# Values and denominators of linear attention in joined matmuls, VectorE's long stages in parts, new engine orders

### Which function is being tuned?

```python
q = jax.nn.elu(q) + 1.0
k = jax.nn.elu(k) + 1.0
kv = jnp.einsum('bhld,bhle->bhde', k, v)
qkv_out = jnp.einsum('bhld,bhde->bhle', q, kv)
denom = jnp.einsum('bhld,bhd->bhl', q, k.sum(axis=2)) + DENOM_EPS
out = qkv_out / denom[..., None]
out = jnp.transpose(out, (0, 2, 1, 3)).reshape(B, L, D)
return residual + out @ Wout
...
x = _layernorm(x + _L0_attn_ref(...))
x = _layernorm(x + _L0_xattn_ref(...))
# router: sigmoid(x @ router_w.T), top 2 of 8, shares divided by their sum
h = jnp.square(jax.nn.relu(jnp.einsum('td,edw->tew', xf, W1e)))
y = jnp.einsum('tew,ewd->ted', h, W2e)
out = jnp.einsum('ted,te->td', y, combine)
x = _layernorm(x + out)
```

### What was edited?

Denominator columns stand next to the value columns in the matmul operand already; now one matmul takes all 136. Its results for (feature half, token tile) pairs lie three, three and two to a bank. VectorE's linear attention has three parts, one for a bank; attended has four (two of statistics, one of roots, one that applies them), project two, settle two, shares five, finish six. The first row's last expert sum is now taken within finish. The lists of the four engines are new in places. The core of the diff:

```diff
+FINISH_PARTS = 6
+OUT_PAIRS = [(c, i) for c in range(NC) for i in range(NT)]
+OUT_TILES = [OUT_PAIRS[n:n + 3] for n in range(0, len(OUT_PAIRS), 3)]
+OUT_COLS = P + HH
...
 def linear_out(b):                                    # TensorE
     emptied(pe, "sum", b, NC - 1)
     emptied(pe, "aq", b, NC - 1)
-    pt = claim("den", b)
-    for i in range(NT):
-        for c in range(NC):
-            ins = pe.matmul(pt[:, (NC * i + c) * HH:(NC * i + c + 1) * HH], QA[:, c, i * P:(i + 1) * P],
-                            KVS[:, c, P:P + HH], start=True, stop=True)
-    ins.then_inc(s["filled"], 1)
-    for g in range(2):
+    for g, pairs in enumerate(OUT_TILES):
         pt = claim("num", b, g)
-        for i in range(2 * g, 2 * g + 2):
-            for c in range(NC):
-                ins = pe.matmul(pt[:, (i % 2) * D + c * P:(i % 2) * D + (c + 1) * P],
-                                QA[:, c, i * P:(i + 1) * P], KVS[:, c, 0:P], start=True, stop=True)
+        for n, (c, i) in enumerate(pairs):
+            ins = pe.matmul(pt[:, n * OUT_COLS:(n + 1) * OUT_COLS], QA[:, c, i * P:(i + 1) * P],
+                            KVS[:, c, 0:OUT_COLS], start=True, stop=True)
         ins.then_inc(s["filled"], 1)
...
-def linear_out(b):                                    # VectorE
-    rl = m["rl"][:, :, :]
-    filled(dve, "den", b)
-    chain(dve.tensor_scalar(rl, bank("den", b)[:, 0:NT * H].rearrange("p (i h) -> p i h", i=NT),
-                            DEN_EPS, None, ALU.add))
-    dve.reciprocal(rl, rl).then_inc(s["dve_emptied"], 1)
-    emptied(dve, "den", b)
+def linear_out(b, part=None):
+    rl = m["rl"][:, :, :].rearrange("p i (c h) -> p (i c) h", c=NC)
...
-    for g in range(2):
+    for g in range(len(OUT_TILES)) if part is None else [part]:
         filled(dve, "num", b, g)
...
+        chain(dve.tensor_scalar(r, pt[:, :, P:OUT_COLS], DEN_EPS, None, ALU.add))
+        chain(dve.reciprocal(r, r))
+        dve.tensor_tensor(OT[:, first:first + n, :].rearrange("p a (h e) -> p a h e", e=HD),
+                          pt[:, :, 0:P].rearrange("p a (h e) -> p a h e", e=HD),
+                          r.unsqueeze(3).broadcast_to([P, n, HH, HD]),
+                          ALU.mult).then_inc(s["dve_emptied"], 1)
...
 def transposed(name, b):                              # TensorE
...
     for c in range(NC):
+        if name == "aoT":
+            emptied(pe, "num", b, (NT * (c + 1) - 1) // 3)
...
 def attended(b, part=None):                           # VectorE
...
-    statistics(b, rows)
-    normalise_rows(m["xr"], m["xr"], b, s["x1_ready"])
+    if part is None or part < 2:
+        statistics(b, rows, row_tiles(part))
+    if part is None or part == 2:
+        roots()
+    if part is None or part == 3:
+        apply_roots(m["xr"], m["xr"], b, s["x1_ready"])
...
 def finish(b, part):
-    if part == 0 and b == 0:
-        statistics(b, lambda i: (s["y_emptied"], y_read[E_ - 1, NT * b + i]))
-    elif part == 0:
-        statistics(b, lambda i: gather_rows(E_ - 1, b, i))
-    elif part == 1:
-        roots()
+    if part < 2:
+        statistics(b, lambda i: gather_rows(E_ - 1, b, i), row_tiles(part))
+    elif part < 4:
+        roots(part == 2, part == 3)
     else:
-        apply_roots(m["xr"], m["xr"], b, s["out_ready"])
+        apply_roots(m["xr"], m["xr"], b, s["out_ready"], row_tiles(part - 4))
...
 PE_ORDER, its head:
-keys 0 0, keys 0 1, turn x1T 0, query 0, kturn 0 0, kv 1 2, kv 1 3, kturn 0 1, qturn 0 0, qturn 0 1, qturn 0 2,
-qturn 0 3, maxima 0 0, maxima 0 1, q 1, sum 1, maxima 0 2, maxima 0 3, linear 1, context 1 0, qturn2 0 0, qturn2 0 1,
-turn aoT 1, qturn2 0 2, qturn2 0 3, attended 1, probs 0 0 0, keys 1 0, values 0 0 0, qturn 1 0, qturn 1 1, qturn 1 2,
+kv 1 2, keys 0 0, turn x1T 0, keys 0 1, query 0, kturn 0 0, kv 1 3, kturn 0 1, qturn 0 0, qturn 0 1, qturn 0 2,
+maxima 0 0, qturn 0 3, maxima 0 1, maxima 0 2, q 1, sum 1, maxima 0 3, qturn2 0 0, linear 1, qturn2 0 1, context 1 0,
+qturn2 0 2, turn aoT 1, qturn2 0 3, attended 1, probs 0 0 0, keys 1 0, values 0 0 0, qturn 1 0, qturn 1 1, qturn 1 2,
...
 DVE_ORDER, its head and its end:
-turn x1T 0, keys 0 0, keys 0 1, query 0, qstack 0, kv 1 2, kv 1 3, maxima 0 0, maxima 0 1, q 1, sum 1, maxima 0 2,
-maxima 0 3, linear 1, csplit 1 0, turn aoT 1, attended 1, keys 1 0, maxima 1 0, maxima 1 1, turn x1T 1, maxima 1 2,
+kv 1 2, turn x1T 0, keys 0 0, keys 0 1, query 0, qstack 0, kv 1 3, maxima 0 0, maxima 0 1, maxima 0 2, q 1, sum 1,
+maxima 0 3, linear 1 0, linear 1 1, linear 1 2, csplit 1 0, turn aoT 1, attended 1 0, attended 1 1, attended 1 2,
+attended 1 3, keys 1 0, maxima 1 0, maxima 1 1, turn x1T 1, maxima 1 2, keys 1 1, maxima 1 3, query 1, norm 0 0,
...
-turn x2T 0, experts 1, shares 0, norm 3 0, experts 2, norm 3 1, experts 3, turn oxT 1, experts 1, project 1,
-experts 5, settle 1, experts 4, turn x2T 1, experts 2, shares 1, experts 4"""
+shares 0 0, shares 0 1, shares 0 2, experts 2, shares 0 3, norm 3 0, shares 0 4, norm 3 1, experts 3, turn oxT 1,
+experts 1, project 1 0, project 1 1, experts 5, settle 1 0, settle 1 1, experts 4, turn x2T 1, experts 2, shares 1 0,
+shares 1 1, experts 4, shares 1 2, shares 1 3, shares 1 4"""
```

More of the change, by code:

```diff
@@ L97 @@
 PE_ORDER = """
-keys 0 0, keys 0 1, turn x1T 0, query 0, kturn 0 0, kv 1 2, kv 1 3, kturn 0 1, qturn 0 0, qturn 0 1, qturn 0 2,
-qturn 0 3, maxima 0 0, maxima 0 1, q 1, sum 1, maxima 0 2, maxima 0 3, linear 1, context 1 0, qturn2 0 0, qturn2 0 1,
-turn aoT 1, qturn2 0 2, qturn2 0 3, attended 1, probs 0 0 0, keys 1 0, values 0 0 0, qturn 1 0, qturn 1 1, qturn 1 2,
-qturn 1 3, maxima 1 0, probs 0 0 1, maxima 1 1, kturn 1 0, probs 0 1 0, qturn2 1 0, turn x1T 1, values 0 0 1,
-maxima 1 2, keys 1 1, qturn2 1 1, probs 0 1 1, values 0 1 0, qturn2 1 2, maxima 1 3, kturn 1 1, query 1, norm 0 0,
@@ new lines @@
+maxima 0 0, qturn 0 3, maxima 0 1, maxima 0 2, q 1, sum 1, maxima 0 3, qturn2 0 0, linear 1, qturn2 0 1, context 1 0,
+qturn2 0 2, turn aoT 1, qturn2 0 3, attended 1, probs 0 0 0, keys 1 0, values 0 0 0, qturn 1 0, qturn 1 1, qturn 1 2,
+qturn 1 3, maxima 1 0, kturn 1 0, probs 0 0 1, maxima 1 1, probs 0 1 0, turn x1T 1, values 0 0 1, maxima 1 2,
+qturn2 1 0, keys 1 1, qturn2 1 1, probs 0 1 1, values 0 1 0, maxima 1 3, query 1, norm 0 0, kturn 1 1, qturn2 1 2,
+qturn2 1 3, values 0 1 1, qturn 2 0, qturn 2 1, qturn 2 2, maxima 2 0, probs 1 0 0, norm 0 1, probs 1 0 1,
@@ L108 @@
+values 1 0 0, maxima 2 1, qturn2 2 0, qturn 2 3, probs 1 1 0, maxima 2 2, values 1 0 1, qturn2 2 1, probs 1 1 1,
+values 1 1 0, maxima 2 3, qturn2 2 2, qturn 3 0, qturn 3 1, values 1 1 1, qturn2 2 3, qturn 3 2, norm 1 0,
+probs 2 0 0, maxima 3 0, probs 2 0 1, norm 1 1, qturn 3 3, qturn2 3 0, maxima 3 1, values 2 0 0, turn oxT 0,
+probs 2 1 0, values 2 0 1, maxima 3 2, values 2 1 0, probs 2 1 1, qturn2 3 1, maxima 3 3, qturn2 3 2, project 0,
 qturn2 3 3, norm 2 0, probs 3 0 0, values 2 1 1, probs 3 0 1, values 3 0 0, norm 2 1, turn x2T 0, probs 3 1 0,
-values 3 0 1, route 0, experts 1, probs 3 1 1, values 3 1 0, experts 2, norm 3 0, values 3 1 1, norm 3 1, experts 3,
@@ L110 @@
-turn oxT 1, experts 2, project 1, experts 3, experts 6, turn x2T 1, route 1, experts 1, experts 4"""
+values 3 0 1, route 0, experts 1, probs 3 1 1, values 3 1 0, experts 2, values 3 1 1, norm 3 0, norm 3 1, experts 3,
+turn oxT 1, experts 2, project 1, experts 4, experts 5, turn x2T 1, experts 1, route 1, experts 4"""
 ACT_ORDER = """
-turn x1T 0, kturn 0 0, kv 1 2, kv 1 3, kturn 0 1, qturn 0 0, qturn 0 1, qturn 0 2, qturn 0 3, q 1, context 1 0,
-qturn2 0 0, qturn2 0 1, turn aoT 1, qturn2 0 2, qturn2 0 3, probs 0 0 0, qturn 1 0, qturn 1 1, qturn 1 2, qturn 1 3,
@@ L114 @@
[L114 to L118, removed]
@@ L119 @@
-norm 3 0, experts 2, norm 3 1, experts 3, turn oxT 1, experts 2, experts 4, experts 4, turn x2T 1, experts 2,
-route 1, experts 4"""
-DVE_ORDER = """
-turn x1T 0, keys 0 0, keys 0 1, query 0, qstack 0, kv 1 2, kv 1 3, maxima 0 0, maxima 0 1, q 1, sum 1, maxima 0 2,
-maxima 0 3, linear 1, csplit 1 0, turn aoT 1, attended 1, keys 1 0, maxima 1 0, maxima 1 1, turn x1T 1, maxima 1 2,
-keys 1 1, maxima 1 3, query 1, norm 0 0, maxima 2 0, norm 0 1, maxima 2 1, maxima 2 2, maxima 2 3, norm 1 0,
-maxima 3 0, norm 1 1, maxima 3 1, turn oxT 0, maxima 3 2, maxima 3 3, project 0, norm 2 0, settle 0, norm 2 1,
@@ L126 @@
-turn x2T 0, experts 1, shares 0, norm 3 0, experts 2, norm 3 1, experts 3, turn oxT 1, experts 1, project 1,
-experts 5, settle 1, experts 4, turn x2T 1, experts 2, shares 1, experts 4"""
+kv 1 2, turn x1T 0, kturn 0 0, kv 1 3, qturn 0 0, kturn 0 1, qturn 0 1, qturn 0 2, qturn 0 3, q 1, qturn2 0 0,
+qturn2 0 1, context 1 0, turn aoT 1, qturn2 0 2, qturn2 0 3, probs 0 0 0, qturn 1 0, qturn 1 1, qturn 1 2, qturn 1 3,
+kturn 1 0, probs 0 0 1, probs 0 1 0, turn x1T 1, qturn2 1 0, qturn2 1 1, probs 0 1 1, norm 0 0, kturn 1 1,
@@ new lines @@
+qturn2 1 2, qturn2 1 3, qturn 2 0, norm 0 1, qturn 2 1, qturn 2 2, probs 1 0 0, probs 1 0 1, qturn2 2 0, qturn 2 3,
```

(156 more changed lines are left out.)

2 lines of the change are left out of this document (removed).

### Where does the old version spend its time?

The page is one execution under the profiler, slowest core; times in us unless marked ns, Lnnn a source line. Parts: engine busy times, 40 slices in busy tenths (PEclk is TensorE's granted clock), DMA queues, the critical chain, the costliest instruction groups (busy, mean ns, idle before and its releaser), DMA issues.

```text
span 325.1 us, 5496 instructions
## 1 busy us (share of the span) xinstructions
PE 292.8 (90%) x1927; PEld 241.0 (74%) x1927; DVE 237.9 (73%) x595; ACT 150.6 (46%) x279; POOL 82.7 (25%) x111
## 2 busy tenths in 40 slices
PE   4999869998899898999999989999999999999780
PEld 4888658887577554655579878888898999998570
DVE  6877864986968497788479996766677576469746
ACT  3484216404665576676843343444344444444230
POOL 4034144000505899200000000552434432000000
PEclk9999978969969999799999978999999999999897
DMA  6960400000000044300000000112111000000102
GB/s 187 307 155 1 132 0 0 2 0 3 1 0 2 0 131 134 93 1 3 0 0 2 0 3 0 42 58 65 34 61 40 0 0 4 0 2 0 65 8 69
DMA packets 18868, 13.04 MB, mean 40 GB/s; under 512 B 3856, under 2 KB 18704, under 8 KB 18704
## 3 DMA queue, kind: packets, MB, share of 16 engines
q1 hardware_dynamic: 18832, 12.60, 13.7%
HBM read 11.54 MB, written 1.05 MB: 39 GB/s over the span
## 4 chain that ended last, share of the span: by engine, by line
PE 74%; DVE 17%; issue 4%; ACT 3%; POOL 2%; DVEq 0%; ACTq 0%; POOLq 0%
PE bank L1421 32%; PE bank L1710 22%; DVE mx L1247 5%; PE bank L1562 3%; PE bank L1438 3%; PE bank L1607 3%; PE bank L1625 2%; PE bank L1650 2%; PE bank L1484 2%; PE bank L1512 1%; DVE xr L1036 1%; PE bank L1477 1%; PE bank L1679 1%; DVE st L1008 1%; DVE xr L1339 1%
## 5 line engine op out<-in xcount | busy, mean ns | idle before, releaser
L942 ACT ACTIVATE xtf<-bank 128x512 f32<-128x512 f32 x48 | 28.8, 600 | 83.8 <-PE bank L1421 83.8
L1322 DVE TENSOR_TENSOR mterm<-xtf 128x512 f32<-128x512 f32 x48 | 35.6, 742 | 41.0 <-ACT xtf L942 40.9
L1247 DVE TENSOR_REDUCE mx<-bank 128x2 f32<-128x512 f32 x64 | 39.9, 683 | 11.0 <-PE bank L1607 10.8
L1710 PE MATMUL bank<-weH,qt 128*128 128x256 f32 x192 | 38.7, 284 | 1.0 <-DVE qt L1327 0.7
L1327 DVE TENSOR_TENSOR qt<-mterm,qt 128x512 fp32r<-128x512 f32 x48 | 34.6, 721 | 1.7
L1710 PEld LDWEIGHTS bank<-weH,qt 128*128 128x128 f32 x192 | 31.4, 190 | 3.3 <-DVE qt L1327 1.8
L705 POOL CAST weH<-raw 128x512 fp32r<-128x512 f32 x12 | 9.1, 759 | 87.1 <-PE bank L1710 87.1
L950 ACT ACTIVATE qt<-xtf 128x512 fp32r<-128x512 f32 x48 | 30.4, 632 | 1.5
L1339 DVE SCALAR_TENSOR_TENSOR xr<-bank,comb,xr 128x256 f32<-128x256 f32 x64 | 26.6, 474 | 1.1 <-PE bank L1710 1.1
L1710 PE MATMUL bank<-weL,qt 128*128 128x256 f32 x96 | 27.1, 282 | 0.0
L1421 PE MATMUL bank<-xtH,weH 128*128 128x512 f32 x48 | 19.8, 412 | 0.0
(11 more groups left out here) (233 smaller groups left out, 715.0 us busy)
## 6 DMA issues: line engine op xcount, KB each, us to landing
raw<-in_L_ffn_w SPq DMA_DIRECT2D x48, 128.0 KB, 2.2
xr<-in_x SPq DMA_DIRECT2D x8, 128.0 KB, 3.0
mterm<-in_mask_Bx1xSxS_bk SPq DMA_DIRECT2D x1, 1024.0 KB, 7.3
out<-xr SPq DMA_DIRECT2D x4, 256.0 KB, 2.2
raw<-in_L_attn_Wqkv SPq DMA_DIRECT2D x3, 256.0 KB, 3.8
cx<-in_ctx SPq DMA_DIRECT2D x2, 256.0 KB, 7.8
raw<-in_L_attn_Wout SPq DMA_DIRECT2D x1, 256.0 KB, 7.5
raw<-in_L_xattn_Wk SPq DMA_DIRECT2D x2, 128.0 KB, 6.2
```

The lines of the kernel that those rows point to most:

```text
L942: act.activation(HID[:, n % 2, :], bank("h", n)[:, :], ACT.Relu).then_inc(s["act_emptied"], 1)
L1247: dve.tensor_reduce(m["mx"][:, i, first:first + 3:2, 0], bank("smax", j, i, n)[:, :].rearrange("p (h k) -> p h k", h=2), AX.X, ALU.max).th ...
L1322: chain(dve.tensor_tensor(HLOW[:, n % 2, :], HID[:, n % 2, :], HID[:, n % 2, :], ALU.mult))
L1710: ins = pe.matmul(y, {"H": HHI, "L": HLO}[x_][:, n % 2, i * P:(i + 1) * P], expert_weights(y_, u)[:, D:2 * D], start=(k == 0 and p == 0 an ...
```

### What were the times without the change?

| what | before |
|---|---|
| median of three executions | 329.01 us |
| the profiled execution | 326.86 us |
| its span | 325.1 us |
| TensorE busy (matmul), 1927 instructions | 292.8 us, 90% |
| VectorE busy, 595 instructions | 237.9 us, 73% |
| ScalarE busy | 150.6 us, 46% |
| GpSimd busy | 82.7 us, 25% |
| mean granted TensorE clock | 0.94 |
| chain that ended last: TensorE, VectorE, issue | 74%, 17%, 4% |
| TensorE busy in 200 to 280 us | 80.0 of 80 us |
| TensorE busy, VectorE busy in 75 to 110 us | 31.28, 25.20 of 35 us |
| TensorE busy, VectorE busy in 110 to 150 us | 36.91, 33.04 of 40 us |
| TensorE busy in 311 to 325 us | 4.76 of 14 us |

### What happened to the run time?

The changed kernel takes 315.56 us (median of five, 315.08 to 317.82) against 329.01 us (median of five in the same comparison, 323.37 to 330.26). Executions of one kernel differ by some 2%, the longer ones mostly with a lower mean granted clock, and the ratios leave out those over 1.5% above the fastest of their kernel.

What follows compares the result with a forecast made beforehand. TensorE was taken as the bound, busy 292.8 of 325.1 us. Removed work net of VectorE's cost (2.4 us) plus new orders (1.5 us) gave 3.9 us off 329.01: 325 us, range 319 to 330 us.

Steps and rivals of the forecast that it cites:

- 2.4 for removed work: Linear attention of both batch rows: 1.8 + 1.1 - 0.5 = 2.4 us gained, the second row's gain counted half.
- The denominator matmuls go, 4.1 us off TensorE: Linear attention: separate denominator passes of 1.95 and 2.54 us go, wider value matmuls add 0.35 us; net 4.1 us.
- VectorE gives back 0.5 to 1 us per batch row, and half the second row's gain is lost: Linear attention: three chained additions and reciprocals delay the quotients' turns 0.5 to 1 us; keys' maxima halve the second row's gain.
- The new orders remove no work; the scattered TensorE waits are worth 1.5 us to them: Named TensorE waits outside the start: some 17 us, short and scattered, of which the new orders win 1.5 us.
- About 185 to 311 us is unbroken expert matmul that the change does not touch, and splitting the shares and the last normalisation removes no work, hence nothing: Late part, about 185 to 311 us: unbroken expert matmul, untouched; gains only before it and in the tail.
- The clock can make it slower: New wait places may put one or two more 20 us stretches at 0.83, 3.4 us each: 332 us; over 2% slower 0.06.
- The tail is unchanged: End of the kernel: the second row's final normalisation stays one serial piece, so nothing is gained there.

Runs made afterwards that it cites:

- both late edits undone: The changed kernel with the second row's routing ahead of the expert stage again and the last normalisation in three parts: 320.47 us.

### Why was the prediction right in its work and wrong in its time?

The main cause of the outcome: the lists of the engines were laid anew around TensorE's waits, in the late part too, where the forecast gave nothing. TensorE waits less in three places: between the first row's turn and its queries (1.62 us before, nothing over 0.25 us after), at the second row's routing (1.27 us, now at most 0.53) and near 303 us, for VectorE in its normalisation of the first row (2.21 us, now 1.58). In the profiled executions the clock fell behind the last two waits, at a cost of 3.4 and 1.7 us, and no longer does; for the first of the two the experiments show the link, for the other they leave it open. Between the two profiled executions 5.9 of 9.0 us lie in the late part, behind 153 us, where the change removes no work.

The forecast gave 3.9 us: 2.4 for removed work and 1.5 for the new orders. Measured are 13.4 us in the first comparison, and 12 us against the 25 executions of the kernel before in another. Part by part, joined matmuls alone gave 3.0 us, the new orders alone 4.7 us, and undoing the later routing and the six-part normalisation in the changed kernel cost 4.3 to 4.9 us. The kernel with all but those two took 320.47 us, 7.0 us under its own comparison, and the first two parts sum to 7.7: the other splits gave nothing that shows there.

A second account is by the clock. Over those 25 executions the median span is 325.7 us at a mean granted clock of 0.937; over the five of the changed kernel it is 313.7 us at 0.96. Clock times span is the span that the same execution would have at the full clock throughout: 304.7 and 300.7 us. So of 12.0 us, 4.0 are work and waits, and 8.0 go with the clock. Of the 8.0, the two late falls are 5.1 and one near 134 us, absent in the changed kernel, is 1.7; the rest isn't placed. That 4.0 is close to the forecast's 3.9 by luck: by the same account joined matmuls alone gave 0.6 us and the orders alone 3.4 to 4.3, by which kernel before they are set against. The split is an account, not a cause for each microsecond (time at the half clock in which TensorE idles costs nothing), and the clock of 0.96 is rounded to about half a per cent, 1 to 2 us.

- *The denominator matmuls go, 4.1 us off TensorE.* Right. The value and denominator lines had 10.3 us of busy time, the joined one 4.2. In the first row, at the full clock both times, 1.95 + 1.89 us became 2.12; the second row's part of the difference is also clock.
- *VectorE gives back 0.5 to 1 us per batch row, and half the second row's gain is lost.* Right in kind, somewhat small: TensorE stood 2.0 us for the quotients with the joined matmuls alone, and 0.7 us more for the context split behind them; the sum had taken off 0.5 us in all beside the halved gain. The forecast's net for this part was 2.4 us; with that part alone the kernel took 324.47 us against 327.51 (0.7%, interval 0.3 to 1.1%).
- *The new orders remove no work; the scattered TensorE waits are worth 1.5 us to them.* This is the first step that failed. With the orders alone the kernel took 322.23 us against 326.93: 4.7 us, 1.5%, interval 0.7 to 2.4%. The waits over a quarter of a microsecond, from 25 us on, sum to 16.4 us before and 12.5 us there. The largest that went is the 1.62 us between the first row's turn and its queries, a line of the chain that could have been priced from the order's diff: one stage of other work was moved into it.
- *About 185 to 311 us is unbroken expert matmul that the change does not touch, and splitting the shares and the last normalisation removes no work, hence nothing.* The second step that failed, and the larger. Only 198 to 303 us was unbroken. At its two ends the stretch held waits of 1.27 and 2.21 us and, behind them, 5.1 us lost to the clock, and the changed lists move the routing and cut the normalisation just there. Work wasn't the question, but what stands ahead of the tile that TensorE waits for. With the second row's shares put back in one place and all else as changed, the kernel took 319.89 us in place of 315.56 (3.4 us more by the ratios to before). With the routing ahead of the expert stage and the normalisation in three parts, it took 320.47 us. And the later routing alone, with whole shares, gave nothing (328.08 against 327.51 us): the 1.27 us wait at the routing became one of 2.17 us for VectorE nine microseconds later. So the later routing did not pay while the shares were whole.
- *The clock can make it slower.* The forecast had the mechanism and its price (3.4 us for such a stretch) and named the low stretch at 180 to 200 us, but counted it as a risk only, not as something the edits would give back. In that stretch TensorE stood 1.27 us at 188.06 us and the next expert groups took nearly twice their time (2.56 us for a group of six matmuls in place of 1.39). In the seven profiles of kernels with a wait of 1.27 or 2.17 us in this stretch (the one before and all six variants) the clock fell behind it each time; in the changed kernel the longest wait there is 0.53 us and it didn't fall. With the later routing alone the stretch behind the old place ran at the full clock and the fall came behind the new wait. Those falls measured 3.4 us (0.62 over nine microseconds) or 1.7 us (0.81).
- *The tail is unchanged.* Right: from TensorE's last matmul to the end of the span 8.6 us before and 8.8 us after.

The Trainium skill, "TensorE: Matmul & The Clock Gate", section "What's actually happening", says that the clock gate has two levels only, the lower when the array is idle and the higher when it is busy. This case's rows agree as to the levels: the same group of six matmuls took 1.39 or 2.56 us. The same page, section "A second HAM failure mode: psum-queue depth-cycling", tells of a bf16 kernel whose frequent short idles between groups made the clock swing. The fall behind a wait of 1.27 us, in a stretch with TensorE 8.46 of 10 us busy, resembles it, but follows one wait of that size and not a row of them.

What stays open: what decides whether the clock falls. The length of the wait alone doesn't: in the kernel before a wait of 1.33 us at 109 us was followed by 20 us at the full clock, while the fall near 134 us (ten microseconds at 0.83) followed waits of 0.92 and 0.48 us; with the orders alone a wait of 1.18 us at 108 us was followed by one.

Nor is the fall near 305 us settled. It followed the wait of 2.2 us there in three of five profiles (the kernel before, the later routing alone, the orders alone), and not in the other two (joined matmuls alone, both late edits undone). It followed none of the three waits of 1.58 us. That is too few to say that the shorter wait prevents it. The six-part normalisation alone gave 1.5 us by the medians (0.4%, interval -0.1 to 0.8%), so its own share isn't clear of zero. The split shares without the later routing weren't tried alone, and the profiles place only 2.7 of the 4.9 us that undoing the two late edits cost. Nor is it shown why the early part, up to 100 us, keeps its low stretches after the change.

### What carries over to other kernels?

When TensorE is the bound, list its waits of over a microsecond one by one and ask of each what the diff's new order puts into it: here a wait cost its length and, when the clock fell behind it, 1.7 to 3.4 us more. Splitting a long stage of a lesser engine is worth pricing by the tile that waits behind it, not by its work. The later routing was worth nothing alone, and the split shares were worth 3.4 to 4.3 us beside it, so a stage moved on one engine is to be followed to its reader on the other.

### What did the runs show of the hardware that was not expected?

The depth of a fall isn't fixed by the wait: behind the same 1.27 us wait nine microseconds ran at a mean of 0.62 in two profiles (before, orders alone) and at 0.81 in three (joined matmuls alone, six-part normalisation alone, both late edits undone). In the two later comparisons the kernel before had executions from 324.3 us at a mean granted clock of 0.950 to 330.45 us at 0.919; the five of the changed kernel stay within 315.08 and 317.82 us, at 0.96 and 0.95.

Small operations on VectorE did not shrink in proportion to their elements: a reciprocal of 128x64 elements took 553 ns in the kernel before, one of 128x24 still 303 ns, an addition over 128x24 175 ns in the changed one. Cut in three, the reciprocals of one batch row went from 553 to about 860 ns (303 + 303 + 253).
